# Banks of the token loop: four for the exponents, one pair for the drive

### What is the reference?

```python
def step(h, inp):
    xt, Bt, Ct, dtt, det = inp
    h = jnp.where(det, jax.lax.stop_gradient(h), h)
    A_bar = jnp.exp(A[None] * dtt[:, :, None])
    h = A_bar * h + dtt[:, :, None] * Bt[:, None, :] * xt[:, :, None]
    yt = jnp.einsum('bdn,bn->bd', h, Ct)
    return (h, yt)
```

### What was edited?

The fills take banks 0 to 3 in turn, and a fill waits for the exponents of the fill four before it. The drives of all tokens take banks 4 and 5. Each half of a drive waits for the addition of the same half of the token before, which reads that bank.

```diff
--- before.py
+++ after.py
@@ -1077,6 +1077,10 @@
             pair_of_groups, kb = divmod(two, FILLS // QD)
             return 2 * pair_of_groups + n, kb
 
+        def fill_bank(f):
+
+            return f % 4
+
         def padded_head(act, g):
             act.wait_ge(xt_ready, unit_no("a3", g) + 1)
             if g >= 2:
@@ -1141,10 +1145,10 @@
                         if dd == 0:
                             if kb == 0:
                                 pe.wait_ge(ss[f"dt_in{dg}"], 16 * PARTS * (c + 1))
-                            if f:
-                                pe.wait_ge(ss["decay"], f - 1 + n)
+                            if f >= 4:
+                                pe.wait_ge(ss["decay"], f - 3 + n)
                         rows = slice(QUAD * dg, QUAD * dg + ROWS_K)
-                        m = pe.matmul(bank[:, n, dd * 64:(dd + 1) * 64], a_stat[rows, kb * 8 + dd, :],
+                        m = pe.matmul(bank[:, fill_bank(f + n), dd * 64:(dd + 1) * 64], a_stat[rows, kb * 8 + dd, :],
                                   dt_mov[rows, :, kb * 8 + dd].rearrange("r (t a) -> r a t", a=PAIRS),
                                       start=True, stop=True)
                         if dd == 7:
@@ -1155,12 +1159,12 @@
                 sc, tq = divmod(s_, SUB)
                 if tq == 0:
                     pe.wait_ge(ss[f"u_in{sc % 2}"], 16 * 4 * (sc // 2 + 1))
-                if s_ >= 2:
-                    pe.wait_ge(ss["h"], 2 * (s_ - 1))
                 for pair in (0, 2, 1, 3):
                     pg, pp = divmod(pair, 2)
+                    if s_ and pp == 0:
+                        pe.wait_ge(ss["h"], 2 * s_ - 1 + pg)
                     rows = slice(64 * pg, 64 * pg + ROWS_K)
-                    m = pe.matmul(bank[:, 2 + pg + 2 * (s_ % 2), pp * DI:(pp + 1) * DI], b_stat[rows, sc % 2, 2 * tq + pp, :],
+                    m = pe.matmul(bank[:, 4 + pg, pp * DI:(pp + 1) * DI], b_stat[rows, sc % 2, 2 * tq + pp, :],
                                   u_mov[rows, sc % 2, 2 * tq + pp, :], start=True, stop=True)
                 m.then_inc(ss["b"], 1)
 
@@ -1278,7 +1282,7 @@
                 dg, kb = fill_place(f)
                 k8 = dg * (FILLS // QD) + kb
                 to = decay[c % 2].rearrange("p a t d u -> p (a t) (d u)")[:, :, 16 * k8:16 * (k8 + 1)].rearrange("p x (d u) -> p x d u", u=2)
-                act.activation(to, bank[:, f % 2, :].rearrange("p (d x u) -> p x d u", d=8, u=2), ACT.Exp).then_inc(ss["decay"], 1)
+                act.activation(to, bank[:, fill_bank(f), :].rearrange("p (d x u) -> p x d u", d=8, u=2), ACT.Exp).then_inc(ss["decay"], 1)
 
             def take_turned(c):
                 act.wait_ge(ss["gt_psum"], c + 1)
@@ -1452,7 +1456,7 @@
                     of = slice(2 * n, 2 * n + 2)
                     dve.wait_ge(ss["ah"], 2 * s_ + 1 + n)
                     now = hstate[:, s_ % 2, of, :]
-                    dve.tensor_tensor(now, bank[:, 2 + n + 2 * (s_ % 2), :].rearrange("p (a d) -> p a d", d=DI), now, ALU.add)\
+                    dve.tensor_tensor(now, bank[:, 4 + n, :].rearrange("p (a d) -> p a d", d=DI), now, ALU.add)\
                        .then_inc(ss["h"], 1)
 
             def gate(c, n):
```

### What does the profiler show before the change?

The page is one execution under the profiler, slowest core; times in us unless marked ns, Lnnn a source line. Parts: engine busy times, 40 slices in busy tenths (PEclk is TensorE's granted clock), DMA queues, the critical chain, the costliest instruction groups (busy, mean ns, idle before and its releaser), DMA issues.

```text
span 2448.1 us, 41915 instructions
## 1 busy us (share of the span) xinstructions
PE 2009.7 (82%) x15732; PEld 1266.7 (52%) x15732; DVE 1449.5 (59%) x3752; ACT 892.3 (36%) x1505; POOL 213.9 (9%) x215
## 2 busy tenths in 40 slices
PE   2699976687875677899997438999999999979996
PEld 1477753455553444567775224444444444437775
DVE  5843335655565455422334555999999999953332
ACT  1444423333432333443432234444444434313331
POOL 0400000000000000000001330001010101000000
PEclk9899987777887677899999665555555555569998
DMA  6000022212002122100001333111211111110000
GB/s 244 0 1 0 0 48 47 57 37 40 2 0 54 41 57 57 47 1 0 0 0 35 90 104 51 44 44 39 46 41 43 40 45 42 35 75 1 0 0 17
DMA packets 173102, 93.31 MB, mean 38 GB/s; under 512 B 90032, under 2 KB 166752, under 8 KB 172128
## 3 DMA queue, kind: packets, MB, share of 16 engines
q1 hardware_dynamic: 171432, 91.08, 15.1%
q10 hardware_dynamic: 1536, 0.40, 0.1%
HBM read 68.09 MB, written 22.96 MB: 37 GB/s over the span
## 4 chain that ended last, share of the span: by engine, by line
PE 43%; issue 33%; DVE 15%; ACT 3%; POOL 2%; DMA 2%; SPq 1%; ACTq 0%; POOLq 0%; DVEq 0%
PE bank L815 10%; PE bank L798 9%; PE bank L1177 5%; PE bank L1147 5%; DVE arena L1455 4%; DVE arena L1448 4%; PE bank L1163 3%; DMA arena<-arena 2%; PE bank L1096 2%; ACT arena L1281 1%; PE bank L466 1%; DVE arena L490 1%; PE bank L522 1%; PE bank L567 1%; POOL rstd L261 1%
## 5 line engine op out<-in xcount | busy, mean ns | idle before, releaser
L815 PEld LDWEIGHTS bank<-arena 128*128 128x128 f32 x3520 | 422.1, 198 | 58.0 <-issue 40.7
L815 PE MATMUL bank<-arena 128*128 128x128 f32 x3520 | 427.7, 282 | 16.4 <-DVE y L983 14.6
L1281 ACT ACTIVATE arena<-bank 128x512 f32<-128x512 f32 x512 | 277.9, 595 | 390.1 <-PE bank L1147 390.1
L798 PE MATMUL bank<-normed_t,arena 128*128 128x512 f32 x896 | 408.7, 605 | 7.3 <-DVE arena L926 4.4
L1448 DVE TENSOR_TENSOR arena<-arena 128x512 f32<-128x512 f32 x512 | 330.9, 692 | 80.6 <-ACT arena L1281 46.0
L980 DVE SCALAR_TENSOR_TENSOR y<-bank,gates,y 128x128 f32<-128x128 f32 x480 | 135.2, 344 | 354.0 <-PE bank L815 352.3
L1147 PEld LDWEIGHTS bank<-arena 18*128 18x128 bf16 x4096 | 201.7, 115 | 254.9 <-ACT arena L1281 184.1
L1455 DVE TENSOR_TENSOR arena<-bank,arena 128x512 f32<-128x512 f32 x512 | 330.2, 691 | 0.0
L1147 PE MATMUL bank<-arena 18*128 18x64 bf16 x4096 | 275.9, 281 | 58.8 <-DMA arena<-dtp_scr 32.9
L1177 PE MATMUL bank<-arena 128*32 128x256 f32 x2048 | 276.8, 634 | 2.1 <-DVE arena L1455 2.1
L798 PEld LDWEIGHTS bank<-normed_t,arena 128*128 128x128 f32 x896 | 166.9, 194 | 188.4 <-issue 175.2
(11 more groups left out here) (266 smaller groups left out, 2000.7 us busy)
## 6 DMA issues: line engine op xcount, KB each, us to landing
arena<-q_scr SPq DMA_DIRECT2D x48, 192.0 KB
arena<-k_scr SPq DMA_DIRECT2D x48, 192.0 KB
arena<-dtp_scr SPq DMA_DIRECT2D x192, 48.0 KB
arena<-up_scr SPq DMA_DIRECT2D x128, 72.0 KB
arena<-bp_scr SPq DMA_DIRECT2D x128, 36.0 KB
arena<-in_f_up SPq DMA_DIRECT2D x2, 2048.0 KB
arena<-in_f_down SPq DMA_DIRECT2D x2, 2048.0 KB
q_scr<-arena SPq DMA_DIRECT2D x8, 384.0 KB, 2.6
```

Source lines behind the costliest of these rows:

```text
L798: pe.matmul(bank[:, u % 4, :], up[:, u * P:(u + 1) * P], normed_t[:, :], start=True, stop=True)\
L815: m = pe.matmul(bank[:, 4 + i % 2, t_ * D:(t_ + 1) * D], hidden(k, i, f, slice(t_ * P, (t_ + 1) * P)), down[:, (h0 + f) * D:(h0 + f + 1) * ...
L1281: act.activation(to, bank[:, f % 2, :].rearrange("p (d x u) -> p x d u", d=8, u=2), ACT.Exp).then_inc(ss["decay"], 1)
```

### What were the times without the change?

| what | value |
| --- | --- |
| device time, median of 3 runs | 2449.52 us (2442.83 to 2450.09) |
| the profiled execution's own time | 2450.01 us |
| its span | 2448.1 us |
| mean granted clock of TensorE, share of full speed | 0.758 |
| PE (TensorE matmul) busy | 2009.7 us, 82% |
| PEld (weight load, overlaps PE) busy | 1266.7 us, 52% |
| DVE (VectorE) busy | 1449.5 us, 59% |
| ACT (ScalarE) busy | 892.3 us, 36% |
| POOL (GpSimd) busy | 213.9 us, 9% |

### What did the forecast say?

TensorE and VectorE were nearly full in the token loop; the change was to make each step a serial chain of 4.65 us against 2.63. 2449.5 + 515 - 15 = 2950 us, range 2850 to 3010.

### Faster or slower?

The edit cost 16.0% of the run time.

The kernel became slower: 2841.4 us (median of 4, 2837.35 to 2842.65) against 2449.81 us for the kernel before in the same rounds, a ratio of 1.1603 (95% interval 1.1578 to 1.1627). The forecast was 2950 us with a range from 2850 to 3010; the direction was right and the size too large.

The account below looks back on a forecast made before the run.

Parts of the forecast that it names:

- The overlap of two steps goes, and drive, read-out and VectorE's four operations follow one another: Token loop: the drive waits for step s's additions, the next multiplication for the read-out behind it; two steps no longer overlap.
- A step takes 4.65 us: Token loop: the serial chain's terms give 4.65 us a step against 2.63, so 515 us more over 255 steps.
- multiplications and additions: VectorE in the token loop: 2.48 us from the multiplication to the end of the additions, read from 1901.98 to 1904.46.
- Two hand-offs, 0.16 and 0.18 us: Token loop: 0.16 us from the additions' end to the drive, 0.18 us from the read-out's end to the multiplication.
- The drive up to the read-out, 0.96 us less 0.21 for its first matmul: TensorE in the token loop: about 0.75 us for three matmuls behind the second addition; the first starts behind the first addition.
- Gate and norm, and the fills, run inside waits of others: Token loop: with four exponent banks, fills, gate and norm run inside others' waits; gain only a few us ahead of the loop.
- 15 us back, from a start a few us shorter and a quicker last chunk: Start-up and last chunk: 15 us taken off for a few us gained ahead of the loop and possibly quicker TensorE without fills.
- One in eight that more idle time brings TensorE's full clock back: TensorE granted 2.4 GHz instead of 1.2: about 0.9 us less a step, to some 2750 us; chance one in eight.
- The strongest way to the other side: Token loop: VectorE's 2.48 us alone set the step, 256 steps save 0.15 us each, about 2411 us; no separate chance given.

### Why was the prediction right about the way and wrong about the size?

The main cause of the slowdown is an order. With one pair of banks the drive of token s+1 must wait until VectorE has added the drive of token s. TensorE takes its instructions in order, and behind that drive stands the read-out of token s-1, whose end VectorE needs before it may overwrite the old state. So a step became one chain: drive, read-out, two multiplications, two additions, 4.24 us instead of 2.63. With the later wait alone and all banks as before the kernel took 2860 us; with the whole change and the read-out moved ahead of the drive it took 2456 us; the change took 2841 and the kernel before 2450.

The Trainium skill, "TensorE: Matmul & The Clock Gate", section Part 3, The mechanism, says that matmuls start and end in program order. The trace agrees for this pair: the read-out's input was ready a token earlier, and yet it starts 0.54 us behind the held drive in the step shown of the changed kernel.

Point by point:

- *The overlap of two steps goes, and drive, read-out and VectorE's four operations follow one another.* Right. The multiplication waited for a read-out in 254 of 256 steps, 426.0 us in all, against 28 times and 34.3 us before.
- *A step takes 4.65 us.* Wrong, and this is the step of the prediction that failed: it measured 4.24. Three terms were too large, each read from a row of the kernel before in which something else had been the last to end:

| term | forecast | measured |
| --- | --- | --- |
| end of the additions to the drive | 0.16 | 0.06 |
| drive behind the second addition, up to the read-out | 0.75 | 0.54 |
| read-out | 1.08 | 1.08 |
| end of the read-out to the multiplication | 0.18 | 0.07 |
| multiplications and additions | 2.48 | 2.49 |
| step, us | 4.65 | 4.24 |

  Over 255 steps the 0.41 us are 105 us, nearly all of the 109 us by which the forecast missed.
- *Two hand-offs, 0.16 and 0.18 us.* In the kernel before, the drive started 0.16 us after the additions while TensorE still had fills in hand (without fills, in its last chunk, it was 0.06: the additions of 2150.36 end at 2151.68, the drive starts at 2151.74, rows below), and the multiplication started 0.18 us after the read-out because VectorE still had additions in hand. The additions that started at 1903.18 were followed by the multiplication at 1904.38, 1.20 us later, and the multiplication at 1901.98 by those additions, also 1.20 us later: VectorE went from one to the next without a pause. Neither gap was the price of a semaphore.
- *The drive up to the read-out, 0.96 us less 0.21 for its first matmul.* The 0.21 was an allowance that no row showed. In the full loop of the kernel before, the last fills ran between the drive's matmuls. TensorE there, at the step of the forecast:

```profile
1901.73 0.71 PE L1147 MATMUL bank<-arena 18*128 18x64 bf16 x10
1902.16 0.39 PE L1163 MATMUL bank<-arena 18*128 18x256 bf16 x1
1902.26 0.29 PE L1147 MATMUL bank<-arena 18*128 18x64 bf16 x2
1902.35 0.42 PE L1163 MATMUL bank<-arena 18*128 18x256 bf16 x1
1902.37 0.40 PE L1147 MATMUL bank<-arena 18*128 18x64 bf16 x4
1902.59 0.60 PE L1163 MATMUL bank<-arena 18*128 18x256 bf16 x2
1903.12 1.08 PE L1177 MATMUL bank<-arena 128*32 128x256 f32 x8
```

  Its last chunk has no fills, and shows the drive by itself:

```profile
2150.36 1.32 DVE L1455 TENSOR_TENSOR arena<-bank,arena 128x512 f32<-128x512 f32 x2
...
2151.73 0.13 PEld L1163 LDWEIGHTS bank<-arena 18*128 18x128 bf16 x4 [1.86 <-DVE arena L1455]
2151.74 0.60 PE L1163 MATMUL bank<-arena 18*128 18x256 bf16 x4 [0.98 <-DVE arena L1455]
2152.27 0.20 PEld L1177 LDWEIGHTS bank<-arena 128*32 128x32 f32 x8 [0.41 <-issue]
```

  Four matmuls in 0.60 us, the read-out 0.53 behind their start. It was in the trace before the change, and would have given 0.53 for the term of 0.75. Nor did taking one matmul off the front shorten it: four of them and three of them both take 0.60 us. Those of the two halves (partitions 0 to 17 and 64 to 81) run side by side: of the three in the changed kernel's step, two start at 2106.05 and the third at 2106.24.
- *Gate and norm, and the fills, run inside waits of others.* Right: the mean step over all of the loop is 4.24 us, as long as the step from 2103.50 to 2107.74 us of its trace, which has no gate and no norm, and as the last chunk's 4.23 us, which has no fills.
- *15 us back, from a start a few us shorter and a quicker last chunk.* Right in size by luck, wrong in its parts. With four banks the 32 fills ahead of the loop no longer take turns with the exponents, 15.9 us less by two kernels that differ in nothing else. In the two profiled executions of the comparison the additions begin 21.1 us earlier, but 5.4 of them lie ahead of the first fill (1460.04 before, 1454.68 after), where nothing was changed. The last chunk brought nothing: in the changed kernel two of its multiplications start at 2548.55 and 2552.78, a step of 4.23 us, at a granted clock of 0.50 as in the kernel before.
- *One in eight that more idle time brings TensorE's full clock back.* It did not: in the stretches measured within the loop TensorE was busy 194.08 of 200 us before and 291.22 of 400 after, at a granted clock of 0.50 in both. The price put on it had a slip: 0.9 us a step over 255 steps is 230 us, which would have given some 2720 us and not 2750.
- *The strongest way to the other side, that the read-out does not hold the multiplication and the kernel takes 2411 us.* It does hold it: moving the read-out ahead of the drive took 385 us away.

### What carries over to other kernels?

Before a buffer is taken away from one stage, look at what stands behind that stage in its engine's queue: a wait put on an instruction is put on all behind it, and here the costly delay was the read-out's, not the drive's. When a ring shrinks from two to one, issue first what is ready and somebody waits for, and last what now has to wait; that move turned a loss of 16% into one of 0.2%. And take the terms of a chain that will be serial from a stretch where the receiver already stands waiting (here the last chunk, for the drive): a gap between two instructions in a full pipeline measures whatever ended last.

### What did the runs show that was not expected?

Hand-offs between VectorE and TensorE are short when the receiver stands waiting: 0.06 us from the end of the additions to the first matmul, 0.07 us from the end of the read-out to the multiplication. The ends of matmuls are modelled, so the 0.07 is less firm than the 0.06; the sum of read-out and hand-off, 1.15 us from the start of the one to the start of the multiplication, does not depend on it.

Small matmuls on different partitions share TensorE. Three drive matmuls of about 0.4 us each, on partitions 0 to 17 and 64 to 81, take 0.60 us together, and four take no longer. The Trainium skill, "TensorE: Matmul & The Clock Gate", section Part 3, The mechanism, says that such row groups overlap, and the trace agrees.

Starts of matmuls can cross where the partitions differ. In the kernel before, all sixteen fill matmuls of a step stand ahead of the drive in the program, and yet by the records above the last six start behind the drive's first (at 1902.26 and later, against 1902.16). The same section says that starts keep the program's order; in these records they do not, and the measurement decides, with the reserve that the times of pipelined matmuls are partly modelled.

More idle time on TensorE changed nothing in its granted clock: 0.50 (1.2 GHz) with 194.08 of 200 us busy before, and 0.50 with 291.22 of 400 us after.
